# Last feed-forward batch: down products chunk by chunk in four banks, each chunk's residual, norm and store beside the next chunk

### Which function is being tuned?

```python
def _layernorm(x, axis=-1, eps=1e-05):
    m = jnp.mean(x, axis=axis, keepdims=True)
    v = jnp.var(x, axis=axis, keepdims=True)
    return (x - m) / jnp.sqrt(v + eps)

def _L1_ffn_ref(input, SU_ug, SU_dp, Wscale_ug, Wscale_dp, W_up, W_gate, W_down):
    ...
    x = fwht(x * SU_ug) / SCALE
    x_up = x @ W_up.T * (Wscale_ug[:INTER] * SCALE)
    x_gate = x @ W_gate.T * (Wscale_ug[INTER:] * SCALE)
    x = jax.nn.silu(x_gate) * x_up
    x = fwht(x * SU_dp) / SCALE
    x = x @ W_down.T * (Wscale_dp * SCALE)
    return x.reshape(input.shape)

x = _layernorm(x + _L1_attn_ref(x, ...), axis=-1)
x = _layernorm(x + _L1_ffn_ref(x, ...), axis=-1)
```

### What was edited?

For the last batch alone the loop order of the down products is turned: chunk outside, k inside. Each chunk has a bank of its own (banks 0 to 3), and its last product signals. VectorE does residual, statistics, variance and normalisation one chunk at a time, GpSimd raises one variance at a time, and each chunk has a store of its own. Wait counts are shifted to fit. Batches 0 to 2 keep their code.

```diff
 @block.sync
-            store(BATCH - 1)
-            sp.wait_ge(out_stored, 16 * BATCH)
+            for i, c in enumerate(LAST_CHUNKS):
+                sp.wait_ge(ln_ready, primed(LAST_NORM + i + 1))
+                sp.dma_start(out[:, BATCH - 1:BATCH, c:c + 1], x[:, BATCH - 1:BATCH, c:c + 1]).then_inc(out_stored, 16)
+            sp.wait_ge(out_stored, 16 * (BATCH - 1 + NCH))
 @block.gpsimd
-            with pool.Fori(0, BATCH) as b:
+            with pool.Fori(0, BATCH - 1) as b:
                 ln_power(pool, 3 * BATCH + b)
+            for i, c in enumerate(LAST_CHUNKS):
+                pool.wait_ge(ln_var_ready, LAST_NORM + i + 1)
+                nc.gpsimd.tensor_tensor(ln_rstd[:, TAIL, c:c + 1], ln_var[:, TAIL, c:c + 1], half[:, 0:1],
+                                        ALU.pow).then_inc(ln_rstd_ready, 1)
 @block.vector
-            for step in tail1_steps(BATCH - 1):
-                step()
+            dve.wait_ge(ln_ready, primed(LAST_NORM))
+            for i, c in enumerate(LAST_CHUNKS):
+                x_c = x[:, BATCH - 1, c, :]
+                dve.wait_ge(down1_done, BATCH + i)
+                nc.vector.scalar_tensor_tensor(res[:, c, :], ps[:, c, 0:C], 1 / W_SCALE,
+                                               x_c, ALU.mult, ALU.add).then_inc(res_ready, 1)
+                dve.wait_ge(res_ready, primed(LAST_NORM + i + 1))
+                nc.vector.bn_stats(bn[:, TAIL, c, :], res[:, c, :]).then_inc(bn_ready, 1)
+                dve.wait_ge(bn_ready, LAST_NORM + i + 1)
+                nc.vector.memset(wait_carrier[:, :], 0.0)
+                nc.vector.bn_aggr(moments[:, TAIL, c, :], bn[:, TAIL, c, :]).then_inc(moments_ready, 1)
+                dve.wait_ge(moments_ready, LAST_NORM + i + 1)
+                nc.vector.tensor_scalar(ln_var[:, TAIL, c:c + 1], moments[:, TAIL, c, 1:2], LN_EPS, None,
+                                        ALU.add).then_inc(ln_var_ready, 1)
+                dve.wait_ge(ln_rstd_ready, LAST_NORM + i + 1)
+                nc.vector.tensor_scalar(x_c, res[:, c, :], moments[:, TAIL, c, 0:1], ln_rstd[:, TAIL, c:c + 1],
+                                        ALU.subtract, ALU.mult).then_inc(ln_ready, 1)
 @block.tensor
+                def down(k, place, c, first, end):
+                    for i, (h, w) in enumerate(((hid1_hi, dn_hi), (hid1_lo, dn_hi), (hid1_hi, dn_lo))):
+                        last = nc.tensor.matmul(place, h[:, k, c * TOK:(c + 1) * TOK], w[:, k, :],
+                                                start=(first and i == 0), stop=(end and i == 2))
+                    return last
+                def hid_kept(k):
                     if k == FT - 2:
                         pe.wait_ge(hid1_lo_ready, primed((b + 1) * FT))
                     elif k == 0:
                         pe.wait_ge(hid1_lo_ready, primed((b + 1) * FT - 2))
+                if not more:
+                    for c in LAST_CHUNKS:
+                        for k in range(FT):
+                            if c == LAST_CHUNKS[0]:
+                                hid_kept(k)
+                            last = down(k, ps[:, c, 0:C], c, k == 0, k == FT - 1)
+                        last.then_inc(down1_done, 1)
+                    return
```

More of the change, by code:

```diff
@@ L227, in build_program @@
         TAIL, FRONT = 0, 1
+        LAST_CHUNKS = (0, 1, 2, 3)
+        LAST_NORM = 4 * BATCH - 1
         def ln_power(pool, n, s=TAIL):
@@ L1638, in pe_ffn1 @@
                 pe.wait_ge(res_ready, primed(3 * BATCH + b))
-                for k in range(FT):
+                def down(k, place, c, first, end):
[4 more added lines that the diff above has]
+                def hid_kept(k):
                     if k == FT - 2:
@@ L1643, in pe_ffn1 @@
                         pe.wait_ge(hid1_lo_ready, primed((b + 1) * FT - 2))
-                    for c in range(NCH):
[L1645 to L1649, removed]
+                if not more:
[6 more added lines that the diff above has]
+                    return
+                for k in range(FT):
+                    hid_kept(k)
+                    for c in range(NCH):
+                        last = down(k, ps[:, 2 + c // 2, (c % 2) * C:(c % 2 + 1) * C], c, k == 0 and c % 2 == 0, k == FT - 1 and c % 2 == 1)
                 last.then_inc(down1_done, 1)
```

### What did one profiled run look like?

The page is one execution under the profiler, slowest core; times in us unless marked ns, Lnnn a source line. Parts: engine busy times, 40 slices in busy tenths (PEclk is TensorE's granted clock), DMA queues, the critical chain, the costliest instruction groups (busy, mean ns, idle before and its releaser), DMA issues.

```text
span 1229.5 us, 23813 instructions
## 1 busy us (share of the span) xinstructions
PE 1105.7 (90%) x8763; PEld 703.4 (57%) x8776; DVE 859.3 (70%) x1698; ACT 615.1 (50%) x1849; POOL 88.3 (7%) x61
## 2 busy tenths in 40 slices
PE   5757989885579999999999999999999998979997
PEld 3422233333346667766676867666867666736664
DVE  3875468777658888568888478888478886285454
ACT  3776887873345555345555245555155554133332
POOL 1100000000031001000101000100001010000000
PEclk8888999997789999999999999999999997999999
DMA  1401000110200000000000000000000003000000
GB/s 64 199 35 65 1 31 31 48 61 0 67 19 2 0 0 18 1 1 1 0 0 18 1 1 1 0 0 1 1 2 1 0 0 125 1 18 1 34 34 35
DMA packets 7406, 28.21 MB, mean 23 GB/s; under 512 B 1584, under 2 KB 2096, under 8 KB 6448
## 3 DMA queue, kind: packets, MB, share of 16 engines
q1 hardware_dynamic: 7344, 27.35, 6.1%
HBM read 21.05 MB, written 2.10 MB: 19 GB/s over the span
## 4 chain that ended last, share of the span: by engine, by line
issue 77%; DVE 9%; PE 8%; ACT 2%; DMA 2%; POOL 1%; POOLq 0%; DVEq 0%; ACTq 0%; SPq 0%
PE ps L1219 2%; PE ps L1243 1%; PE ps L1276 1%; PE ps L1209 1%; DVE region_b_sb L764 1%; ACT region_b_sb L431 1%; PE ps L1259 1%; DMA region_b_sb<-in_w_ff 1%; DMA region_b_sb<-in_w_out 1%; DVE region_a_sb L789 1%; DVE region_b_sb L782 1%; DVE x_sb L255 1%; DVE bn_sb L239 1%; DVE region_b_sb L784 1%; PE ps L1227 1%
## 5 line engine op out<-in xcount | busy, mean ns | idle before, releaser
L1394 PE MATMUL ps<-region_a_sb 128*128 (+1 forms) x768 | 185.8, 379 | 2.1 <-ACT region_b_sb L508 2.1
L1379 PE MATMUL ps<-region_a_sb 128*128 128x512 f16 x576 | 132.0, 382 | 10.6 <-ACT region_b_sb L499 6.6
L431 ACT ACTIVATE region_b_sb<-ps 128x1024 f32<-128x1024 f32 x128 | 123.2, 1026 | 29.1 <-PE ps L1209 29.1
L514 ACT ACTIVATE region_b_sb<-ps 128x256 f32<-128x256 f32 x128 | 52.0, 406 | 127.4 <-PE ps L1394 127.4
L1394 PEld LDWEIGHTS ps<-region_a_sb 128*128 128x128 f16 x768 | 72.3, 98 | 72.1 <-issue 4.8
L922 DVE RECIPROCAL region_b_sb<-region_b_sb 128x512 f32<-128x512 f32 x32 | 107.3, 3353 | 1.1
L1379 PEld LDWEIGHTS ps<-region_a_sb 128*128 (+1 forms) x576 | 56.0, 98 | 72.3 <-ACT region_b_sb L499 6.9
L372 POOL TENSOR_TENSOR region_b_sb<-region_b_sb,half_sb 128x8 f32<-128x8 f32 x32 | 52.4, 1637 | 576.1 <-DVE region_b_sb L927 576.1
L539 ACT ACTIVATE region_a_sb<-ps 128x128 f32<-128x128 f32 x256 | 67.1, 284 | 49.1 <-PE ps L1544 49.1
L1630 PE MATMUL ps<-region_b_sb,region_a_sb 128*128 128x512 f16 x384 | 85.2, 384 | 4.9 <-DVE region_b_sb L1128 4.8
L550 ACT ACTIVATE region_b_sb<-ps,region_b_sb 128x64 f32<-128x64 f32 x256 | 78.0, 336 | 20.4 <-DVE region_b_sb L1004 20.4
(11 more groups left out here) (168 smaller groups left out, 2060.0 us busy)
## 6 DMA issues: line engine op xcount, KB each, us to landing
w_out_sb<-in_w_all SPq DMA_DIRECT2D x16, 448.0 KB, 4.1
xs_sb<-x_sb SPq DMA_DIRECT2D x8, 512.0 KB, 3.2
region_b_sb<-in_w_ff SPq DMA_DIRECT2D x3, 1024.0 KB, 4.8
region_b_sb<-in_x_t SPq DMA_DIRECT2D x4, 512.0 KB, 3.5
x_sb<-in_x SPq DMA_DIRECT2D x1, 2048.0 KB, 7.7
region_b_sb<-in_w_out SPq DMA_DIRECT2D x1, 2048.0 KB, 9.2
region_a_sb<-in_w_ug SPq DMA_DIRECT2D x1, 2048.0 KB, 8.3
out_x<-x_sb SPq DMA_DIRECT2D x4, 512.0 KB, 2.7
```

What stands on the lines that cost most here:

```text
L431: nc.scalar.activation(probs[:, s % 4], ps[:, 2 * (s % 2):2 * (s % 2) + 2, :], ACT.Exp).then_inc(exp_done, 1)
L1379: last = nc.tensor.matmul(ps[:, bank, :], columns_of(w, k, p, n * 128, 128), xp[:, k, :], start=(i == 0), stop=(i == len(products) - 1))
L1394: last = nc.tensor.matmul(ps[:, c % 2, :], xp[:, k, c * TOK:(c + 1) * TOK], columns_of(w, k, p, QKS, VG), start=(i == 0), stop=(i == len(p ...
```

### How long did it take before?

| what | value |
|---|---|
| median of 3 runs (lowest to highest) | 1226.99 us (1225.91 to 1227.49) |
| the profiled execution, its own time | 1231.38 us |
| the profiled execution, span of the trace | 1229.5 us |
| busy share of the span: TensorE, VectorE, ScalarE, GpSimd | 90%, 70%, 50%, 7% |
| store of one batch (out_x, 512 KB, x4), median issue to landing | 2.7 us |
| load of a table (in_cos, 32 KB), issue to landing | 2.6 us |

### What was predicted before the run?

TensorE was taken to bound the time until the last down products end, with nothing overlapping afterwards. Steps -3.4, stall +0.5 and store -0.1 gave -3.0 us, so 1224.0 us, with 1222.6 to 1225.6 us eight times in ten.

### What happened to the run time?

New time over old: 0.9971, so close to no change.

The changed kernel takes 1224.52 us (median of 12 runs, 1222.48 to 1227.32), the kernel before, run beside it, 1228.02 us (12 runs). The ratio is 0.9971, with a 95% interval of 0.9959 to 0.9982: between 2.2 and 5.0 us were saved, 3.5 us by the medians.

What follows compares the result with a forecast made beforehand.

Steps and rivals of the forecast that it cites:

- steps behind the last product: End of the program, after the last down product: some 3.4 of 5.83 us go, about 2.4 us stay.
- the residual of one chunk: VectorE's residual in the last batch: falls from 1.22 to about 0.41 us, measured by a 128x256 operation.
- the power of one column: GpSimd's power in the last norm: an estimated 0.57 us for one column, 0.44 us less than for four.
- TensorE stall about 0.5 us: Last batch's first chunk: k = 6 is asked for at about 1211.9 us, last low part ends at 1212.32 us.
- TensorE sets the pace: Last batch after the stall: a chunk takes TensorE 2.66 us for 24 products, VectorE 2.4 us.
- the slower outcome that the forecast feared most: Last batch's chunks take over 4.2 us each and queue on VectorE, end about 1229.5 us; slower overall given 0.05.
- the last store gain 0.1 us: Last store, a quarter of the bytes: gains 0.1 us, little more, from landings of 2.7 us (512 KB) and 2.6 us (32 KB).

### Why was the prediction right?

The kernel became 3.5 us faster by the medians (1224.52 against 1228.02 us, ratio 0.9971, 0.9959 to 0.9982), where 3.0 us and 1224.0 us were forecast. That the time itself came so near is partly luck: the forecast was taken from 1226.99 us, the kernel before then took 1.0 us more beside the changed one, and the forecast gain was too small by 0.5 us. The main cause is the overlap: the residual, statistics, power and normalisation of three chunks run beside the products of the next one, so that 2.40 us of such work stand behind the last product where 5.83 us stood before. It is shown by holding VectorE until all products are done, with everything else of the change kept: the stretch from the first of these products to the end is then 22.58 us, against 15.68 us with the change and 19.56 us before, and the kernel took 1232.34 us, slower than before.

Point by point:

- The forecast let about 3.4 of the 5.83 us of steps behind the last product go. The traces give 3.43 us. The residual, statistics and normalisation were priced by an operation on 128x256 elements, the power by a straight line through four and eight columns, and they held: the residual of one chunk was put at 0.41 us and took 0.42 to 0.43, the power of one column at 0.57 us and took 0.54 to 0.56.
- It let TensorE stall about 0.5 us, since the first chunk reaches k = 6, the seventh of eight slices of the hidden features, before their float16 low parts are ready. The products took 11.13 instead of 10.64 us, 0.49 more. With the new order alone and the old steps behind it the stretch was 0.50 us longer than before; with two chunks to a piece, where 36 products stand ahead of that k and not 18, the stall was gone.
- It gave VectorE 2.4 us for a chunk and TensorE 2.66 us, so that TensorE sets the pace. VectorE took 2.37 us from residual to the end of the normalisation and then waited 0.17 to 0.26 us for TensorE. This margin is why the slower outcome that the forecast feared most, chunks of over 4.2 us that queue up on VectorE, did not come.
- It let the last store gain 0.1 us, little more. This is the term that was mis-sized. From the end of the normalisation to the end of the span it went from 3.09 to 2.15 us, 0.94 us less. With one store of the whole batch put back into the changed kernel these were 3.12 us again (the kernel took 1227.02 us). The forecast took the load of a 32 KB table, 2.6 us, as the floor of a small transfer. That was no measure of a store at the end: it is a load, issued third in a row at the start of the program with loads of 384 and 64 KB ahead of it (whether the queue or the direction made it slow was not measured). The four 128 KB stores landed in 1.7 us by the median.

Of the Trainium skill, the page "DMA: Bandwidth & Descriptors" (section "Anatomy of one DMA — SWDGE (gpsimd) path") fits a transfer as about 2.0 us plus its bytes at 436 GB/s, for transfers that GpSimd's software issues; an estimate by it gives 0.9 us less for 128 KB than for 512 KB. This case's stores, which go through the hardware queue (hardware_dynamic in the profile), agree roughly with the slope (1.7 us at 128 KB, 2.0 at 256 KB, 2.7 at 512 KB, so 1.0 us less for 128 KB than for 512 KB) and not with the constant, which would be about 1.4 us.

So the sum was -3.43 + 0.49 - 0.94 = -3.88 us in the trace, where -3.4 + 0.5 - 0.1 = -3.0 us was forecast. The larger difference of the two profiled spans, 8.5 us, is no gain of the change: 4.6 us of it lie ahead of the changed stretch, whose start moved by up to 5.5 us among six traces that do the same work up to there. With one store put back, and the code ahead the same as in the changed kernel, it started at 1209.05 us, near the 1209.94 us of before and not near 1205.32 us.

What stays open: whether the stall could be had back at four chunks, by putting the products with the last two low parts at the end of the first chunk. It wasn't tried. Nor is it settled by the times alone how much the smaller stores give: the traces say 0.9 us, the timed ratios with four stores and with one (0.9971 and 0.9990, each within about 0.0013) differ by 2.3 us and can't tell this from 0.9 us.

### What carries over to other kernels?

At the end of a program, what counts is the work that can only start after the last product: cut the last piece so that its epilogue is small, and check that one piece's epilogue on the other engines (here 2.4 us) is shorter than one piece's products (2.66 us). A loop turned so that pieces finish early also asks for its inputs earlier: count how many products stand ahead of the first that needs the newest input. A change of a few microseconds in a program whose earlier part varies by as much is read from the stretch it acts on, and the timed ratio then has to agree with it.

### What did the runs show of the hardware?

- A store of 128, 256 and 512 KB to the output landed in 1.7, 2.0 and 2.7 us after its issue, by the median.
- GpSimd's power took 0.54 to 0.56, 0.69, 1.01 and 1.64 us for 1, 2, 4 and 8 columns of float32 on 128 partitions: by an estimate from these, about 0.15 us a column and 0.4 us besides.
- Four chunks of the residual and norm in a row, with nothing else to wait for, stood 2.28 us apart although one takes 2.37 us from start to end: the next residual began some 0.1 us before the end of the normalisation ahead of it, as the profile has it.
- The residual of four chunks took 1.22 us whether VectorE read it from two PSUM banks or from four.
